# Second and third block of a spectral mixing kernel: first-stage DFT jobs in threes at four places and in pairs at two, in place of pairs at eight

## The chip, the cores and the metric

The kernel runs on all 8 cores of one Trainium2 chip. The time is that of the device in microseconds (us), taken on the slowest core, as a median over runs.

## What is computed

x has the shape (4, 512, 128, 128). The reference transforms it over its last two axes, runs a small complex MLP on a part of the modes, transforms back, mixes the channels and adds x:

```python
Z = jnp.fft.rfft2(x, axes=(-2, -1), norm='ortho')
# Zr, Zi: real and imaginary part with channels split into 8 groups of 64
hr, hi = _complex_linear(Zr, Zi, w1_real, w1_imag, b1_real, b1_imag)
hr, hi = gelu(hr), gelu(hi)
yr, yi = _complex_linear(hr, hi, w2_real, w2_imag, b2_real, b2_imag)
yr, yi = _softshrink(yr, 0.01), _softshrink(yi, 0.01)
# the first 64 x 33 modes are replaced by yr, yi; the others stay Zr, Zi
y = jnp.fft.irfft2(Zr_out + 1j * Zi_out, s=(h, w), axes=(-2, -1), norm='ortho')
y = jnp.einsum('oc,bchw->bohw', fuse_w, y)
return x + y
```

## The kernel before

Each core has one half of the rows of one image. The work falls into a forward part (0 to about 230 us), which is laid out as a list of jobs, and a mixing part behind it, which goes over 16 tiles of 4 rows. The forward part goes over four blocks of 128 channels (`cb` 0 to 3; "second block" is `cb` 1). The stages of a block:

- `s1`, 16 jobs of 8 channels: DFT over the width (line 471; 16 matmuls in the program, 32 in the trace, with weights of 64 columns). Its input is a chunk of x for two jobs, in one of four buffers `xbuf`. The result is copied to `Bw`, one half by ScalarE (line 585), the other by VectorE (line 708).
- `s2`, 5 jobs in blocks 1 to 3: DFT over the height (lines 488, 491), result to `modes`, halves by ScalarE (598, 599) and VectorE (720, 721).
- `l1` and `l2`, 6 jobs each: the two layers of the MLP (line 504). ScalarE applies gelu to l1 (line 604, two instructions) and writes `hid`; for l2 it writes four relus to `shrunk` (line 615), and VectorE makes the soft-shrinkage from them with two subtractions (lines 693, 695).
- `t`, 5 jobs: transposes (line 512), copied to `V` by ScalarE (623, 624) and VectorE (726, 727).
- `i1`, 4 jobs, and `i0`: transform back over the height (lines 540, 517). ScalarE writes `E_hi` (633), VectorE then `E_lo` (703), both go to DRAM (`spill`).
- `i2` and `mix`: transform back over the width, mixing of channels.

All s1 jobs of block cb+1 stand among the jobs of block cb, so that they fill in where the MLP waits for other engines. Where they stand is written out by hand: `MLP_ORDER` (line 48) is the order of s2, l1, l2 and t jobs in blocks 1 to 3, and `S1_PAIR_BEFORE` (line 51) names the jobs ahead of which two s1 jobs are put. `forward_jobs()` (from line 92) builds the list `JOBS`. TensorE, ScalarE and VectorE go through it in this order (the last two through `COPIES`, which differs from it in one place of the last block).

PSUM has four slots of two banks. `slots()` (from line 138) gives them out in turn, so in blocks 1 and 2 a job takes over the slot of the job four places ahead of it. On TensorE each job first waits for its inputs and for the copies that empty its slot, by `wait_for` with `taken(*JOBS[BEFORE[n]])`. For an s1 slot these are the copies of ScalarE and of VectorE, for l1 the gelus, for l2 the relus. SyncE issues the next load of x behind each odd s1 job (line 329, for the last ones line 332), in the order of `JOBS` too; at s2 job 4 of block 2 stand four loads of `et` (line 326).

Of the kernel before, what the change touches and what calls it, by code (L numbers as in the profile page):

```python
# [47 lines left out]
MLP_ORDER = (("s2", 0), ("s2", 1), ("l1", 0), ("s2", 2), ("l1", 1), ("l2", 0), ("s2", 3),  # L48
             ("l1", 2), ("s2", 4), ("l2", 1), ("l1", 3), ("l2", 2), ("l1", 4), ("l2", 3), ("l1", 5),
             ("t", 0), ("t", 1), ("l2", 4), ("l2", 5))  # L50
S1_PAIR_BEFORE = (("s2", 0), ("l1", 1), ("l1", 2), ("l1", 3), ("l1", 4), ("l1", 5))
FIRST_ORDER = (("s1", 8), ("s2", 0), ("s1", 2), ("s2", 1), ("s1", 2), ("l1", 0), ("s2", 2), ("l1", 1), ("l2", 0), ("s1", 2),
               ("l1", 2), ("l2", 1), ("l2", 2), ("s1", 2), ("t", 0), ("next", 2), ("s2", 3), ("s2", 4), ("next", 2), ("l1", 3), ("s2", 5),
               ("next", 2), ("l1", 4), ("l2", 3), ("next", 2), ("l1", 5), ("l2", 4), ("next", 2), ("l2", 5), ("t", 1), ("next", 2))
# [37 lines left out]
def forward_jobs():  # L92

    last = CB - 1
    jobs = []
    first_s1 = iter([("s1", j, 0) for j in range(S1_JOBS)])  # L100

    def last_rows_back(cb):
        return [("i1", 3, cb), ("i0", 0, cb)]

    for cb in range(CB):
        next_s1 = iter([("s1", j, cb + 1) for j in range(S1_JOBS)] if cb < last else [])

        def some_s1(n=1):
            return [job for _, job in zip(range(n), next_s1)]

        for stage, j in FIRST_ORDER if cb == 0 else MLP_ORDER:
            if cb == 0:
                if stage == "s1":
                    jobs += [job for _, job in zip(range(j), first_s1)]
                elif stage == "next":
                    jobs += some_s1(j)
                else:
                    jobs.append((stage, j, cb))
                continue
            if cb == last and (stage, j) in I2_BEFORE:  # L120
                jobs.append(("i2", I2_BEFORE.index((stage, j)), cb))
            if (stage, j) in S1_PAIR_BEFORE:
                jobs += some_s1(2)
            jobs.append((stage, j, cb))
            if cb == last and (stage, j) == ("s2", 0):
                jobs += last_rows_back(cb - 1)
        if cb < last:
            jobs += some_s1(2)
            jobs += [("i1", 0, cb), ("i1", 1, cb), ("t", 2, cb), ("t", 3, cb), ("t", 4, cb)]
            jobs += some_s1(S1_JOBS) + [("i1", 2, cb)] + (last_rows_back(cb) if cb < last - 1 else [])  # L130
        else:
            jobs += [("i1", 0, cb), ("i1", 1, cb), ("t", 2, cb), ("t", 3, cb), ("mix", 0, cb), ("t", 4, cb), ("i1", 2, cb), ("i1", 3, cb)]
            jobs += [("mix_next", 0, cb), ("i0", 0, cb), ("i2", FIRST, cb), ("i2", FIRST + 1, cb), ("mix", 1, cb), ("i2", FIRST + 2, cb)]
            jobs += [("mix_next", 1, cb)] + [("i2", j, cb) for j in range(FIRST + 3, len(AHEAD))]
    return jobs
# [21 lines left out]


JOBS = forward_jobs()
SLOT, BEFORE, I2_SLOTS = slots()  # L160
DONE = {job: n + 1 for n, job in enumerate(JOBS)}
# [687 lines left out]
```

How the kernel before makes its waits and increments, by code:

```python
        def spilled_modes(eng, s):  # L292
            eng.wait_ge(spilled[s % EB], (s // EB + 1) * SPILLS)
# [9 lines left out]
        def tile_in(eng, m):  # L304
            eng.wait_ge(x_in[m % XB], (CB * X_CHUNKS // XB + m // XB + 1) * 16)
# [1 line left out]
        @block.sync  # L308
# [7 lines left out]
            def spill_modes(cb, j, rows, done):  # L316
                s = cb * I1_JOBS + j
                for part, (E, ready) in enumerate(((E_hi, "e_act"), (E_lo, "e_dve"))):
                    sp.wait_ge(evac[ready], s + 1)
                    m, p0, p1 = part * KN + 2 * I1_KW * j, 2 * rows.start, 2 * rows.stop
                    sp.dma_start(spill_store[cb, p0:p1, m:m + 2 * I1_KW, :].rearrange("p m c -> p (m c)"),
                                 E[p0:p1, s % EB, :, :].bitcast(fp32).rearrange("p m c -> p (m c)")).then_inc(done, 16)
# [7 lines left out]
            def load_tile(m):  # L331
                sp.dma_start(xbuf[:, m % XB, :], xp[m, :, :]).then_inc(x_in[m % XB], 16)
            load_chunk(1)
            sp.dma_start(cst[:, SN:NCONST], const[:, SN:NCONST]).then_inc(const_in, 16)
            for q in range(2, XB):
                load_chunk(q)
            for stage, j, cb in JOBS:
                if stage == "s1" and (j + 1) * S1_C % XC == 0:
                    q = cb * X_CHUNKS + (j + 1) * S1_C // XC - 1 + XB
                    sp.wait_ge(job_done, DONE[stage, j, cb])
                    if q < CB * X_CHUNKS:
                        load_chunk(q)
                    else:
```

## Time and profile before

| | |
|---|---|
| median of 3 runs | 477.13 us (476.22 to 492.08) |
| profiled execution | 477.99 us |
| its span on the slowest core | 476.2 us |
| spans of the 8 cores | 471.4 to 476.2 us |
| TensorE (PE) busy | 446.9 us, 94% |
| VectorE (DVE) busy | 293.6 us, 62% |
| ScalarE (ACT) busy | 190.5 us, 40% |
| GpSimd (POOL) busy | 93.1 us, 20% |

The span goes from the first to the last instruction of a core. PE is TensorE, DVE VectorE, ACT ScalarE, SP SyncE. In a timeline a row merges instructions of one kind in a row; an x behind it counts them. Matmuls of 32-bit floats show twice in the trace. The start of a row and that of the next on the same engine give how long a job holds the engine; the duration is a little longer, as instructions overlap. "idle before" names what released the engine.

### The profile page before, as it was taken

To read this page: it belongs to the slowest core of one execution; us is meant where nothing else is said; L and a number is where in the kernel's file an instruction comes from. 1 tells how busy PE (TensorE), PEld (TensorE's weight loads), DVE (VectorE), ACT (ScalarE), POOL (GpSimd) and SP (SyncE) were. 2 spreads that over 40 slices of the span, in tenths; PEclk is the share of its full clock that TensorE was granted. 3 is DMA by queue.
4 is the path that set the end of the run, shared out by engine and by line. 5 is a ranking of instruction groups with operands and counts; after the bars stand their busy time and mean duration, and the time that the engine had idled before them with its cause. 6 is when DMAs were issued, how large, how long until landed. Compare 5 with 4: busy or idle time off the path is not lost.

```text
span 476.2 us, 9827 instructions; the slowest of 8 cores (471.4 to 476.2 us)
## 1 busy us (share of the span) xinstructions
PE 446.9 (94%) x3998; PEld 364.9 (77%) x3998; DVE 293.6 (62%) x594; ACT 190.5 (40%) x368; POOL 93.1 (20%) x93
## 2 busy tenths in 40 slices
PE   2599999899999999999898899999999999999996
PEld 2597887688776887768765688888888888888885
DVE  0124536733569355686568687787777777777762
ACT  1127557435686456864596222212211211211210
POOL 2000000000001000000210244344334334334330
PEclk9989999999999999999999999999999999999999
DMA  7994646996457936786122689977777777764113
GB/s 196 298 321 168 246 151 209 298 339 268 158 198 240 339 154 181 264 274 258 48 65 110 206 223 258 314 257 250 257 242 246 261 269 227 237 217 204 80 54 132
DMA packets 49563, 103.76 MB, mean 218 GB/s; under 512 B 3056, under 2 KB 35824, under 8 KB 41584
## 3 DMA queue, kind: packets, MB, share of 16 engines
q1 hardware_dynamic: 49072, 102.08, 65.0%
q0 software_dynamic: 448, 1.06, 0.9%
q8 instruction: 32, 0.52, 0.5%
q14 instruction: 11, 0.09, 0.1%
HBM read 69.58 MB, written 33.55 MB: 217 GB/s over the span
## 4 chain that ended last, share of the span: by engine, by line
PE 80%; DVE 7%; DMA 5%; ACT 5%; issue 1%; SPq 1%; DVEq 0%
PE ps L448 12%; PE ps L446 12%; PE ps L447 12%; PE ps L504 10%; PE ps L471 9%; PE ps L440 6%; PE ps L488 6%; PE ps L491 6%; PE ps L540 5%; DMA xbuf<-xw 4%; ACT shrunk L615 3%; DVE E_lo L703 2%; PE ps L512 1%; DVE modes L695 1%; ACT E_hi L633 1%; DVE modes L693 1%
## 5 line engine op out<-in xcount | busy, mean ns | idle before, releaser
L446 PE MATMUL ps<-u_hi,fuse_hi 128*128 128x512 f32 x256 | 101.5, 396 | 0.5 <-DVE ot_even L749 0.5
L448 PE MATMUL ps<-u_hi,fuse_lo 128*128 128x512 f32 x256 | 101.2, 395 | 0.0
L447 PE MATMUL ps<-u_lo,fuse_hi 128*128 128x512 f32 x256 | 101.1, 395 | 0.0
L471 PE MATMUL ps<-cst,xbuf 128*64 128x66 f32 x2048 | 72.5, 232 | 16.8 <-DMA xbuf<-xw 13.4
L471 PEld LDWEIGHTS ps<-cst,xbuf 128*64 128x64 f32 x2048 | 67.6, 145 | 25.7 <-issue 19.7
L794 POOL TENSOR_TENSOR u_lo<-modes,u_hi 128x512 fp32r<-128x512 f32 x32 | 41.4, 1293 | 87.4 <-ACT u_hi L571 73.1
L794 POOL TENSOR_TENSOR u_lo<-fuse_raw,u_hi 128x512 fp32r<-128x512 f32 x32 | 41.5, 1297 | 82.8 <-ACT u_hi L571 70.5
L448 PEld LDWEIGHTS ps<-u_hi,fuse_lo 128*128 128x128 f32 x256 | 48.4, 189 | 10.7
L446 PEld LDWEIGHTS ps<-u_hi,fuse_hi 128*128 128x128 f32 x256 | 48.3, 189 | 9.2 <-DVE ot_even L749 0.7
L447 PEld LDWEIGHTS ps<-u_lo,fuse_hi 128*128 128x128 f32 x256 | 48.4, 189 | 8.7 <-issue 0.2
L571 ACT ACTIVATE u_hi<-modes 128x512 fp32r<-128x512 f32 x32 | 20.3, 633 | 80.8 <-DVE modes L676 80.8
L488 PE MATMUL ps<-cst,Bw 128*128 128x128 f32 x262 | 51.1, 277 | 0.8 <-ACT Bw L585 0.6
L571 ACT ACTIVATE u_hi<-fuse_raw 128x512 fp32r<-128x512 f32 x32 | 20.3, 634 | 77.0 <-DVE fuse_raw L676 77.0
L672 DVE SCALAR_TENSOR_TENSOR modes<-ps,e,xbuf 128x128 f32<-128x128 f32 x128 | 36.0, 344 | 22.7 <-PE ps L440 22.7
L491 PE MATMUL ps<-cst,Bw 128*128 128x128 f32 x256 | 49.5, 274 | 0.0
L672 DVE SCALAR_TENSOR_TENSOR fuse_raw<-ps,e,xbuf 128x128 f32<-128x128 f32 x128 | 36.0, 344 | 21.0 <-PE ps L440 20.9
L693 DVE TENSOR_TENSOR modes<-shrunk,modes 128x704 f32<-128x704 f32 x24 | 21.4, 893 | 44.5 <-ACT shrunk L615 44.5
L615 ACT ACTIVATE shrunk<-ps,shrink_b 128x352 f32<-128x352 f32 x96 | 45.0, 566 | 3.3 <-PE ps L504 3.0
L440 PEld LDWEIGHTS ps<-g_parts,et 128*128 128x128 f32 x256 | 39.4, 192 | 8.0 <-issue 2.6
L440 PE MATMUL ps<-g_parts,et 128*128 128x256 f32 x256 | 41.8, 287 | 2.2 <-DMA et<-spill 2.2
L488 PEld LDWEIGHTS ps<-cst,Bw 128*128 128x128 f32 x262 | 40.3, 191 | 3.4 <-ACT Bw L585 0.7
L708 DVE COPY Bw<-ps 128x264 f32<-128x264 f32 x64 | 25.7, 428 | 26.3 <-PE ps L471 25.8
(56 smaller groups left out, 518.3 us busy)
## 6 DMA issues: line engine op xcount, KB each, us to landing
xbuf<-xw SPq DMA_DIRECT2D x31, 1024.0 KB, 7.1
et<-spill SPq DMA_DIRECT2D x64, 256.0 KB, 5.5
xbuf<-xp SPq DMA_DIRECT2D x16, 1024.0 KB, 9.5
out<-ot_even SPq DMA_DIRECT2D x8, 1024.0 KB, 7.4
spill<-E_hi SPq DMA_DIRECT2D x14, 512.0 KB, 6.2
spill<-E_lo SPq DMA_DIRECT2D x14, 512.0 KB, 7.4
out<-modes SPq DMA_DIRECT2D x7, 1024.0 KB, 7.4
xbuf<-xw SPq DMA_DIRECT2D x2, 512.0 KB, 7.9
```

What stands on the lines that cost most here:

```text
L440: last = mm(i2_out(m, k)[:, h, :, :], et[m % ETB][:, h, k * P:(k + 1) * P], g_parts[:, :, :], start=True, stop=True)
L446: mm(mix_out(o), w_hi, u_hi[m % 2][:, k, :], start=(k == 0), stop=False)
L447: mm(mix_out(o), w_hi, u_lo[m % 2][:, k, :], start=False, stop=False)
L448: return mm(mix_out(o), w_lo, u_hi[m % 2][:, k, :], start=False, stop=(k == CB - 1))
L471: last = mm(bank(n, i // 4)[h0:h0 + H // 2, (i % 4) * SN:(i % 4 + 1) * SN], xc[:, q % XB, c0 + i, h0:h0 + H // 2], f_w, start=True, stop=True)
L488: last = mm(o, re, f_hr, start=True, stop=real_only)
L491: last = mm(o, im, f_hi, start=False, stop=True)
L504: last = mm(bank(n, i)[:, 0:LN], mlp_w[:, cb % 2, layer + parts[i][0], :], src[i], start=True, stop=True)
L571: copy(u_hi[m % 2][:, k, :], u[m % 2][:, k, :], ACT.Copy).then_inc(uhi_ready, 1)
L615: last = copy(shrunk[:, j % 2, sign, i, :], bank(n, i)[:, 0:LN], ACT.Relu, scale=1.0 - 2 * sign, bias=shrink_b[:, sign, g:g + 1])
L672: last = nc.vector.scalar_tensor_tensor(rows[:, h, :], i2_out(m, k)[:, h, 0, :], e0[:, k, m * TH + h:m * TH + h + 1], x_in_tile[:, h, :], ...
L794: nc.gpsimd.tensor_tensor(u_lo[m % 2][:, k, :], u[m % 2][:, k, :], u_hi[m % 2][:, k, :].bitcast(fp32), ALU.subtract).then_inc(ulo_ready, 1)
```

## The change

In blocks 1 and 2 the s1 jobs of the next block are put ahead of fewer jobs: two ahead of s2.0 as before, three ahead of l1.1, three ahead of l1.3, three ahead of l1.5, and three ahead of i1.0; the last two stay behind t.4. Block 0 keeps its order. The line numbers of the changed kernel are one lower from line 122 on.

```diff
-S1_PAIR_BEFORE = (("s2", 0), ("l1", 1), ("l1", 2), ("l1", 3), ("l1", 4), ("l1", 5))
+S1_BEFORE = {("s2", 0): 2, ("l1", 1): 3, ("l1", 3): 3, ("l1", 5): 3}
...
-            if (stage, j) in S1_PAIR_BEFORE:
-                jobs += some_s1(2)
+            jobs += some_s1(S1_BEFORE.get((stage, j), 0))
             jobs.append((stage, j, cb))
...
         if cb < last:
-            jobs += some_s1(2)
+            jobs += some_s1(2 if cb == 0 else 3)
```

TensorE in the second block, from l1.2 to i1.1, before. `modes,mlp_w` is l1, `hid,mlp_w` is l2, `cst,xbuf` is s1 (x32 are two jobs), `cst,modes` is t, `V,cst` is i1:

```order
L504 MATMUL ps<-modes,mlp_w 128x352 x2
L488 MATMUL ps<-cst,Bw 128x128
L504 MATMUL ps<-hid,mlp_w 128x352 x2
L471 MATMUL ps<-cst,xbuf 64x66 x32
L504 MATMUL ps<-modes,mlp_w 128x352 x2
L504 MATMUL ps<-hid,mlp_w 128x352 x2
L471 MATMUL ps<-cst,xbuf 64x66 x32
L504 MATMUL ps<-modes,mlp_w 128x352 x2
L504 MATMUL ps<-hid,mlp_w 128x352 x2
L471 MATMUL ps<-cst,xbuf 64x66 x32
L504 MATMUL ps<-modes,mlp_w 128x352 x2
L512 MATMUL ps<-cst,modes 128x128 x16
```

The same place in the changed kernel, up to i1.0 and i1.1:

```order
L503 MATMUL ps<-modes,mlp_w 128x352 x2
L487 MATMUL ps<-cst,Bw 128x128
L503 MATMUL ps<-hid,mlp_w 128x352 x2
L470 MATMUL ps<-cst,xbuf 64x66 x48
L503 MATMUL ps<-modes,mlp_w 128x352 x2
L503 MATMUL ps<-hid,mlp_w 128x352 x2
L503 MATMUL ps<-modes,mlp_w 128x352 x2
L503 MATMUL ps<-hid,mlp_w 128x352 x2
L470 MATMUL ps<-cst,xbuf 64x66 x48
L503 MATMUL ps<-modes,mlp_w 128x352 x2
L511 MATMUL ps<-cst,modes 128x128 x16
L503 MATMUL ps<-hid,mlp_w 128x352 x4
```

Three s1 jobs (x48) now stand ahead of l1.3 and of l1.5, and none ahead of l1.4; what followed l2.4 and l2.5 as two s1 jobs is now three.

VectorE at the same place, before, from l2.1's subtractions to those of l2.4; `Bw<-ps` are the s1 copies, `modes<-shrunk,modes` begins the subtractions of an l2, `V<-ps` are t:

```order
L693 TENSOR_TENSOR modes<-shrunk,modes 128x2x352
L695 TENSOR_TENSOR modes<-modes,shrunk 128x2x352
L708 COPY Bw<-ps 128x66x4 x2
L693 TENSOR_TENSOR modes<-shrunk,modes 128x2x352
L695 TENSOR_TENSOR modes<-modes,shrunk 128x2x352
L708 COPY Bw<-ps 128x66x4 x2
L693 TENSOR_TENSOR modes<-shrunk,modes 128x2x352
L695 TENSOR_TENSOR modes<-modes,shrunk 128x2x352
L708 COPY Bw<-ps 128x66x4 x2
L726 COPY V<-ps 64x8x64
L727 COPY V<-ps 64x8x64
```

And in the changed kernel:

```order
L692 TENSOR_TENSOR modes<-shrunk,modes 128x2x352
L694 TENSOR_TENSOR modes<-modes,shrunk 128x2x352
L707 COPY Bw<-ps 128x66x4 x3
L692 TENSOR_TENSOR modes<-shrunk,modes 128x2x352
L694 TENSOR_TENSOR modes<-modes,shrunk 128x2x352
L692 TENSOR_TENSOR modes<-shrunk,modes 128x2x352
L694 TENSOR_TENSOR modes<-modes,shrunk 128x2x352
L707 COPY Bw<-ps 128x66x4 x3
L725 COPY V<-ps 64x8x64
L726 COPY V<-ps 64x8x64
```

The subtractions of l2.2 and l2.3 now follow each other, with the copies of s1.8 to s1.10 behind both.

## Rows read from the trace of the kernel before

**Rows 1.** The page, part 1: busy time, share of the span and instructions of each engine.

```profile
PE 446.9 (94%) x3998; PEld 364.9 (77%) x3998; DVE 293.6 (62%) x594; ACT 190.5 (40%) x368; POOL 93.1 (20%) x93
```

**Rows 2.** Busy time by stretches, second and third block; with granted clock, DMA share, GB/s.

```profile
102.00:161.00 59.00, 57.81 (x744) 46.11 (x743) 33.68 (x52) 37.81 (x76) 2.40 (x6) 1.00 0.69 243
161.00:220.00 59.00, 57.94 (x702) 46.49 (x701) 35.45 (x52) 36.46 (x75) 1.11 (x4) 1.00 0.73 242
```

**Rows 3.** Waits of PE, 102 to 161 us: total us, times, longest.

```profile
PE ps L471 <- DVE E_lo L703: 0.4, 1, 0.4
PE ps L471 <- DVE V L727: 0.4, 1, 0.4
PE ps L540 <- DVE V L727: 0.3, 1, 0.3
```

**Rows 4.** Timeline of PE in the second block: start us, us, engine, line, operation.

```profile
124.00 1.35 PE L504 MATMUL ps<-hid,mlp_w 128*128 128x352 f32 x4
125.28 2.09 PE L471 MATMUL ps<-cst,xbuf 128*64 128x66 f32 x64
127.30 1.45 PE L504 MATMUL ps<-modes,mlp_w 128*128 128x352 f32 x4
128.59 1.35 PE L504 MATMUL ps<-hid,mlp_w 128*128 128x352 f32 x4
...
136.46 1.45 PE L504 MATMUL ps<-modes,mlp_w 128*128 128x352 f32 x4
137.75 2.10 PE L512 MATMUL ps<-cst,modes 128*128 128x128 f32 x16
139.68 2.53 PE L504 MATMUL ps<-hid,mlp_w 128*128 128x352 f32 x8
...
144.16 3.70 PE L540 MATMUL ps<-V,cst 128*128 128x512 f32 x8
```

**Rows 5.** Timeline of PE in the first block: three s1 jobs in a row.

```profile
80.03 3.02 PE L471 MATMUL ps<-cst,xbuf 128*64 128x66 f32 x96
```

**Rows 6.** Timeline of ACT in the second block.

```profile
125.39 1.89 ACT L615 ACTIVATE shrunk<-ps,shrink_b 128x352 f32<-128x352 f32 x4
127.15 0.69 ACT L585 ACTIVATE Bw<-ps 128x264 f32<-128x264 f32 x2
128.79 1.00 ACT L604 ACTIVATE hid<-ps,mlp_b 128x352 f32<-128x352 f32 x2 [0.95 <-PE ps L504]
129.97 1.89 ACT L615 ACTIVATE shrunk<-ps,shrink_b 128x352 f32<-128x352 f32 x4 [0.18 <-PE ps L504]
...
137.95 1.00 ACT L604 ACTIVATE hid<-ps,mlp_b 128x352 f32<-128x352 f32 x2 [0.94 <-PE ps L504]
138.84 0.58 ACT L623 ACTIVATE V<-ps 64x512 f32<-64x512 f32 x1
...
141.26 3.67 ACT L615 ACTIVATE shrunk<-ps,shrink_b 128x352 f32<-128x352 f32 x8
```

**Rows 7.** Timeline of DVE in the second block.

```profile
127.31 0.89 DVE L693 TENSOR_TENSOR modes<-shrunk,modes 128x704 f32<-128x704 f32 x1 [2.64 <-ACT shrunk L615]
...
129.16 0.77 DVE L708 COPY Bw<-ps 128x264 f32<-128x264 f32 x2
...
143.19 0.89 DVE L693 TENSOR_TENSOR modes<-shrunk,modes 128x704 f32<-128x704 f32 x1 [1.34 <-ACT shrunk L615]
...
144.97 0.89 DVE L693 TENSOR_TENSOR modes<-shrunk,modes 128x704 f32<-128x704 f32 x1
...
146.82 0.77 DVE L708 COPY Bw<-ps 128x264 f32<-128x264 f32 x2
147.51 1.22 DVE L703 TENSOR_TENSOR E_lo<-ps,E_hi 128x1024 fp32r<-128x1024 f32 x1
148.96 1.23 DVE L703 TENSOR_TENSOR E_lo<-ps,E_hi 128x1024 fp32r<-128x1024 f32 x1 [0.24 <-ACT E_hi L633]
```

**Rows 8.** DMA issues of x chunks: KB each, median us from issue to landing.

```profile
xbuf<-xw SPq DMA_DIRECT2D x31, 1024.0 KB, 7.1
```

## The prediction

> **What bounds the kernel now.** I read the page first: TensorE is busy 94% of the span [rows 1], so a turn in the middle of the program pays only as far as it moves TensorE. Then the stretches of the second block (102 to 161 us) and the third (161 to 220), which are the two that the change touches: in each TensorE is busy about 57.8 of 59 us, and its clock is granted in full [rows 2]. Then TensorE's own waits in the second block: three, together 1.1 us, all behind VectorE at the block's end, where one E_lo and two V copies release it [rows 3]. The middle of the block, where the change is, has none. So two things can happen there: TensorE's work gets cheaper, or a wait arises that wasn't there. Last the three engines' timelines over that middle [rows 4, 6, 7], to see how far each PSUM slot is from being late. I call jobs as the code does, with the block left out: s1.8 is s1 job 8 of the next block, which stands in this one.
>
> **What the change removes.** A block has 8 groups of s1 jobs before and 6 after; the jobs are the same 16. Moved in the second and third block: s1.4, s1.5, s1.8, s1.9, s1.11 relative to the MLP jobs. What a group costs beyond its jobs is read so. From one l2 to the next there are 4.59 us (124.00 to 128.59) [rows 4], in which stand one pair, one l1 and one l2. Two l jobs more in a row cost 2.53 - 1.35 = 1.18 each [rows 4]: 2.36. An s1 job more costs 3.02 for three less 2.09 for two, 0.93 [rows 4, 5]: 1.86. That leaves 0.37 per group, of which I take 0.35 (the rows are rounded). Two groups fewer make -0.70 us per block, all of it on TensorE and nothing beside it, -1.4 us over two blocks.
>
> The Trainium skill (TensorEngine Tiling (Array Packing), Tiling Modes) says that a change of tiling mode drains TensorE, and these s1 matmuls load 64 columns among jobs of 128. This trace agrees, by the 0.37 us of the paragraph above; whether it is a drain or something else, no row here tells.
>
> **What the change adds.** There are four PSUM slots, taken in turn, so each job waits for the copies of the job four places ahead. Before, between l1.2 and t.0 the pattern was s1, s1, l1, l2, and the slot of an s1 pair was taken over by the next s1 pair, that of an l2 by the next l2. Now an s1 slot is taken over by l2.2 (that of s1.5), t.0 (of s1.8) and i1.1 (of s1.11), and each of these copies on VectorE stands behind the subtraction pair of an l2, which itself waits for four relus on ScalarE. I follow this chain in the second block with spacings from the rows. The case with the least cover is a release by VectorE: copy 0.43 us (two take 0.77 [rows 7]), and I take 0.10 us from its end to TensorE's start (in the block's three waits the gap is of that order or less; bounded by 0 below and by the whole 0.3 us of the shortest such wait above [rows 3]).
>
> 1. l2.1 now starts one group and one job earlier: 124.00 - 0.35 - 0.93 = 122.72 [rows 4]. (The first triple brings s1.4 ahead of l1.1; s1.5 goes behind l2.1.)
> 2. Its relus start 1.39 later (124.00 to 125.39), its subtractions 1.92 after that (125.39 to 127.31), the s1.5 copy 1.85 after that (127.31 to 129.16) [rows 6, 7]: 127.88. Plus 0.53: l2.2 can start at 128.41. TensorE is there at 122.72 + 1.28 + 2.95 + 1.29 = 128.24 [rows 4, 5]. **Wait 0.17.**
> 3. l2.2's relus start 1.38 later, at 129.79. Then 1.76 until ScalarE takes l1.4 (125.39 to 127.15), 0.89 for that gelu pair (137.95 to 138.84), and l2.3's relus start at 132.44; subtractions 134.36, copy of s1.8 136.21, t.0 at 136.74 [rows 6, 7]. TensorE is there at 128.41 + 1.18 + 1.18 + 1.28 + 2.95 + 1.29 = 136.29. **Wait 0.45.** This is what the missing s1 pair between l2.2 and l1.4 does: two relu sets come in a row, with a gelu pair between.
> 4. From t.0 to ScalarE's copies 1.09 (137.75 to 138.84), to the eight relus 2.42 (to 141.26), to the second subtraction pair 3.71 (to 144.97), to the next copy 1.85 (to 146.82) [rows 6, 7]: 145.81, plus 0.53: i1.1 can start at 146.34. TensorE: t.0 to i1.0 was 6.41 (137.75 to 144.16), now 0.93 more, so i1.0 at 144.08; i1.1 follows after 1.72 [rows 4], at 145.80. **Wait 0.54.** i1.0 itself waits for l2.5's relus, which end at 140.24 + 3.67 = 143.91 [rows 6]: free, by 0.17.
> 5. Before, i1.1 started at 144.16 + 1.72 = 145.88. Now 146.34: **+0.46 us**. As a sum: -0.70 + 0.17 + 0.45 + 0.54 = +0.46. From i1.1 on the path is E_hi, E_lo, V copies, whose ends already release TensorE [rows 3, 7], so the delay goes through undiminished.
>
> What I cost at nothing: l1.3 behind l2.1's relus (they end at 126.0, it starts at 126.9), l1.5 behind l2.3's (134.3 against 135.0); s1.10 behind the gelus of l1.4; s1.13 behind l2.4's relus. Beside i1.0, the nearest has 0.6 us; if ScalarE ran that much later they would join the chain. The third block shows the same lengths and busy times as the second [rows 2], and everything after it is bound by TensorE [rows 1, 2], so I take the same twice: +0.9 us. The profiled execution, 477.99 us, would be 478.9. The three runs have a median of 477.13, and against that I predict 478.0.
>
> What the row shows of VectorE's queue: l2.1's subtractions begin at 127.31, and the s1 copies behind them at 129.16, with no gap, though ScalarE took its halves of the same jobs at 127.15 [rows 6, 7]. The Trainium skill (PSUM — Partial Sum Buffer, Engine vs sequencer instructions) says that ScalarE's and VectorE's queues are strictly first in, first out. By that rule, and the trace agrees, the three waits stand; if a copy could pass the subtractions, only the -1.4 us would be left.
>
> **DMA.** The loads of x keep their order, but the load behind s1.5 is issued later and now stands in the third block behind four et loads. Chunk 6 of the next block is loaded after s1.5 (ends about 125.0) and read by s1.12 (about 142.0): 17 us, where a load lands in 7.1 [rows 8]. The others have more. Cost 0; the next section has the price if the cover goes.
>
> **Rivals.**
> - **The waits don't arise.** The chains in 2 to 4 rest on differences of 0.2 to 0.5 us at the end of sums of some 20 us. If copies come free in time, -1.4 us: 475.7. For it: the first wait is a mere 0.17. Against: 3 and 4 are anchored on spacings that repeat in each group. Chance 0.15.
> - **The waits are dearer.** Six releases (three per block) at 0.3 us more each than I take, or l1.5 and i1.0 waiting too: +0.9 + 1.8, some 479.8. For it: ScalarE has only 0.6 us per two groups to spare. Chance 0.20.
> - **Slower for real: late x.** If the load behind s1.5 landed after s1.12 is due, TensorE would stand idle, in both blocks. It decides from a landing of 17 us. To lose over 2% (9.5 us) it would need 17 + 4.8 = 22 us twice, three times the median; time 487. For it: 243 GB/s in this stretch and the et loads ahead [rows 2]; against: 10 us of cover. Chance 0.02.
> - My forecast: 0.63.
>
> **How the numbers follow.** The forecast's own spread and the first two rivals reach from 475.7 to 479.8; with some tenths for how a median of a few runs moves (476.22 to 477.13 here) the range is 475.3 to 480.4, and leaves out the late x. A difference under 2% is about what can't be told from no change here. Faster by over 2% would need 9.5 us, and all that can be removed is 1.4: 0.01. Slower by over 2% is the third rival: 0.02. Within 2%: 0.97.
>
> **What would show it.** Right: in the second block TensorE's waits before t.0 and i1.1, each 0.4 to 0.6 us, and a small one before l2.2, each released by a VectorE copy of Bw; no other group turns; the block's length 59.5 in place of 59.0; the same in the third. The removal is right if l2.1 starts about 1.28 us earlier after the block's start. Wrong: no waits and blocks of 58.3 us (first rival), waits on ScalarE's relus, or any wait of s1 on DMA.

## The result, and the profile after

The changed kernel took 479.21 us as a median of 13 runs, the kernel before, run beside it, 477.01 us. The ratio is 1.0042 with a 95% interval of 1.0029 to 1.0055: about 2.0 us slower, no difference by the bound of 2%. In six of its 13 executions, and in five of the other kernel's, the cores of one or both dies ran at a lower clock; the ratio is taken from the others alone, the two medians from all. Predicted were 478.0 us and +0.9 us. In a later comparison on another chip the same kernel came out at 1.0017 (1.0001 to 1.0032), +0.8 us.

The profiled execution took 477.70 us, its slowest core (core 1) a span of 475.9 us. That this span is shorter than before says nothing: how late a core gets to the end of the first block differs from core to core by some 4 us (87.4 to 91.2 us in the kernel before, at TensorE's wait for E_lo). The change is to be read from one landmark to the next. First TensorE's waits in the second block, core 1; this answers to [rows 3], the line numbers being one lower:

```profile
PE ps L490 <- issue: 0.9, 1, 0.9
PE ps L470 <- DVE E_lo L702: 0.4, 1, 0.4
PE ps L539 <- issue: 0.4, 1, 0.4
PE ps L470 <- DVE V L726: 0.4, 1, 0.4
PE ps L539 <- DVE V L726: 0.3, 1, 0.3
PE ps L511 <- issue: 0.2, 1, 0.2
```

The three old waits are unchanged. New are 0.2 us ahead of t.0 (L511), 0.4 us within the i1 jobs, which is i1.1 (L539), and 0.9 us in an s2 job (L490), which is the first one of the third block. "issue" means that the profile shows no releaser. Where they stand, and the wait before l2.2 that the view does not count, is seen in the timeline of PE, core 1, which answers to [rows 4]:

```profile
120.37 1.35 PE L503 MATMUL ps<-hid,mlp_w 128*128 128x352 f32 x4
121.65 3.02 PE L470 MATMUL ps<-cst,xbuf 128*64 128x66 f32 x96
124.60 1.45 PE L503 MATMUL ps<-modes,mlp_w 128*128 128x352 f32 x4
126.07 1.42 PE L503 MATMUL ps<-hid,mlp_w 128*128 128x352 f32 x4
127.33 1.35 PE L503 MATMUL ps<-modes,mlp_w 128*128 128x352 f32 x4
128.51 1.35 PE L503 MATMUL ps<-hid,mlp_w 128*128 128x352 f32 x4
129.79 3.02 PE L470 MATMUL ps<-cst,xbuf 128*64 128x66 f32 x96
132.74 1.45 PE L503 MATMUL ps<-modes,mlp_w 128*128 128x352 f32 x4
134.38 1.94 PE L511 MATMUL ps<-cst,modes 128*128 128x128 f32 x16 [0.20 <-issue]
136.16 2.53 PE L503 MATMUL ps<-hid,mlp_w 128*128 128x352 f32 x8
138.62 3.02 PE L470 MATMUL ps<-cst,xbuf 128*64 128x66 f32 x96
141.65 1.98 PE L539 MATMUL ps<-V,cst 128*128 128x512 f32 x4
144.01 1.96 PE L539 MATMUL ps<-V,cst 128*128 128x512 f32 x4 [0.38 <-issue]
```

From l1.3 to l2.2 there are 124.60 to 126.07, 1.47 us, where an l1 behind s1 took 1.29 before [rows 4]: 0.18 us of waiting with no mark, as a matmul's own duration covers it. From l2.1 to i1.1 there are 120.37 to 144.01, 23.64 us; the prediction's steps give 146.34 - 122.72 = 23.62. The prediction's sign for the removal holds too: counted from the wait for E_lo in the first block (91.23 on core 2 before, 88.88 here), l2.1 started 32.77 us in and starts 31.49 in, 1.28 us earlier. One thing is different from its steps: the three s1 jobs ahead of i1.0 take 3.03 us (138.62 to 141.65), where the other triples take 2.95, and i1.0 starts 0.06 us after the end of ScalarE's relus of l2.5 (141.59, the end of a row of 3.67 us from 137.92). By this it waits there for some 0.08 us, in no list of waits. The copies of VectorE that release l2.2, t.0 and i1.1, same core, answering to [rows 7]:

```profile
125.53 1.11 DVE L707 COPY Bw<-ps 128x264 f32<-128x264 f32 x3
129.45 0.89 DVE L692 TENSOR_TENSOR modes<-shrunk,modes 128x704 f32<-128x704 f32 x1 [2.81 <-ACT shrunk L614]
...
132.12 0.89 DVE L692 TENSOR_TENSOR modes<-shrunk,modes 128x704 f32<-128x704 f32 x1 [0.85 <-ACT shrunk L614]
133.05 0.89 DVE L694 TENSOR_TENSOR modes<-modes,shrunk 128x704 f32<-128x704 f32 x1
133.86 1.10 DVE L707 COPY Bw<-ps 128x264 f32<-128x264 f32 x3
...
143.47 1.11 DVE L707 COPY Bw<-ps 128x264 f32<-128x264 f32 x3
```

Each copy begins where a subtraction pair ends, and TensorE goes on 0.52 to 0.54 us after the copy begins (133.86 to 134.38, 143.47 to 144.01, 125.53 to 126.07): the 0.43 of the copy and the 0.10 that I had taken.

The length of a block I measure as the distance from TensorE's wait for E_lo in one block to the same wait in the next. From the first block to the second this is 59.00 to 59.02 us before and 59.45 to 59.49 after, on all eight cores. From the second to the third it is 59.01 us before (59.02 on one core). After, it depends on the core:

| core | 0 | 1 | 2 | 3 | 4 | 5 | 6 | 7 |
|---|---|---|---|---|---|---|---|---|
| us | 60.02 | 60.59 | 59.44 | 59.76 | 59.46 | 59.46 | 59.45 | 59.49 |

Five cores show +0.43 to +0.48, the prediction's +0.46 of one block. The other three have more, and theirs lies where the order of jobs was not touched, in the s2 job that opens the third block (on core 3 it is 0.3 us and only seen from start to start). Timeline of core 1 there:

```profile
159.45 0.28 PE L490 MATMUL ps<-cst,Bw 128*128 128x128 f32 x1
160.59 0.19 PEld L490 LDWEIGHTS ps<-cst,Bw 128*128 128x128 f32 x1 [1.05 <-issue]
160.59 0.38 PE L490 MATMUL ps<-cst,Bw 128*128 128x128 f32 x1 [0.86 <-issue]
```

A job is cut in the middle, after one of the two passes that the trace shows of a 32-bit matmul; its inputs are there, nobody else is waited for, and still TensorE does nothing for 0.9 us. This I had not foreseen. What stands near it is the DMA. Busy time by stretches (PE, PEld, DVE, ACT, POOL, then granted clock, DMA share, GB/s), for the kernel before, core 2:

```profile
136.00:141.00 5.00, 5.00 (x44) 3.83 (x40) 4.41 (x7) 4.01 (x9) 0.00 (x0) 1.00 0.66 228
141.00:146.00 5.00, 5.00 (x74) 3.27 (x73) 3.57 (x6) 4.47 (x11) 0.55 (x1) 1.00 0.19 52
146.00:151.00 5.00, 4.59 (x49) 3.35 (x49) 4.69 (x7) 4.08 (x6) 1.08 (x4) 1.00 0.95 342
```

And after, core 1, which is about 2 us ahead:

```profile
134.00:139.00 5.00, 4.80 (x37) 3.52 (x38) 3.73 (x7) 4.44 (x9) 0.00 (x0) 1.00 0.48 188
139.00:144.00 5.00, 4.63 (x96) 3.20 (x91) 4.06 (x6) 3.77 (x10) 0.55 (x1) 1.00 0.45 149
144.00:149.00 5.00, 4.58 (x44) 3.35 (x46) 3.72 (x5) 3.64 (x6) 0.17 (x2) 1.00 0.97 308
```

The load behind s1.11, issued at 136.6 before, is issued at 139.8 now, and the next one, behind s1.13, at 144.3 before and at 141.7 now: 7.7 us lay between the two, now 1.9. Before, the DMA engines had emptied (0.19) when the spills began; after, they had not, and the spills land later, by the page: median 9.1 and 11.5 us for E_hi and E_lo, where the page of before has 6.2 and 7.4.

### The profile page after: what moved, and what is told of

Same layout as the page of the kernel before. It is cut to its first block, busy times and chain, and to the rows that moved or that the text cites. A ratio compares the mean times of both kernels' runs of the same rounds, so it can differ in the third digit from the quotient of the medians.

```text
span 475.9 us, 9831 instructions; the slowest of 8 cores (472.1 to 475.9 us)
## 1 busy us (share of the span) xinstructions
PE 444.7 (93%) x3998; PEld 362.3 (76%) x3998; DVE 293.5 (62%) x594; ACT 190.4 (40%) x368; POOL 92.9 (20%) x93
## 4 chain that ended last, share of the span: by engine, by line
PE 81%; DVE 7%; ACT 5%; DMA 4%; issue 2%; SPq 1%; DVEq 0%
PE ps L445 12%; PE ps L447 12%; PE ps L446 12%; PE ps L503 10%; PE ps L470 10%; PE ps L439 6%; PE ps L487 6%; PE ps L490 6%; PE ps L539 6%; DMA xbuf<-xw 3%; ACT shrunk L614 3%; DVE E_lo L702 2%; PE ps L511 1%; DVE modes L694 1%; ACT E_hi L632 1%
## 5 line engine op out<-in xcount | busy, mean ns | idle before, releaser
L470 PE MATMUL ps<-cst,xbuf 128*64 128x66 f32 x2048 | 69.5, 228 | 16.6 <-DMA xbuf<-xw 13.2
L470 PEld LDWEIGHTS ps<-cst,xbuf 128*64 128x64 f32 x2048 | 65.4, 142 | 24.2 <-issue 17.7
L490 PE MATMUL ps<-cst,Bw 128*128 128x128 f32 x256 | 49.7, 274 | 0.9 <-issue 0.9
## 6 DMA issues: line engine op xcount, KB each, us to landing
spill<-E_lo SPq DMA_DIRECT2D x14, 512.0 KB, 11.5
```

Of the source, the lines that this page charges most:

```text
L470: last = mm(bank(n, i // 4)[h0:h0 + H // 2, (i % 4) * SN:(i % 4 + 1) * SN], xc[:, q % XB, c0 + i, h0:h0 + H // 2], f_w, start=True, stop=True)
L490: last = mm(o, im, f_hi, start=False, stop=True)
```

## The experiments

Two theories. **W**: the +0.46 per block are the three waits of TensorE for slots whose copies stand behind VectorE's subtractions, less what two groups fewer save. **I**: the gap in s2.0 of the third block comes from the DMA engines being full at the end of the second. Their rivals are named in the expectations.

The first four ran on a chip on which the clock was not granted in full: the core means are 0.93 to 0.97, the kernel before took 494.94 us there, and the intervals are about 0.35% to each side. Their times decide nothing, and with a slower TensorE the waits shrink too; I use them only for where waits stand. The next four ran on a second chip with the clock at 0.99 and above, the last three on a third with such a clock. "Distance" is that of the two waits for E_lo, from the second block to the third.

### VectorE's copies first

```diff
 COPIES.insert(COPIES.index(("t", 3, CB - 1)) + 1, ("i1", 1, CB - 1))
+DVE_COPIES = list(COPIES)
+for block in (1, 2):
+    for s1_job, l2_job in ((5, 1), (8, 3), (11, 5)):
+        DVE_COPIES.remove(("s1", s1_job, block + 1))
+        DVE_COPIES.insert(DVE_COPIES.index(("l2", l2_job, block)), ("s1", s1_job, block + 1))
...
-            for job in COPIES:
+            for job in DVE_COPIES:
```

> The changed kernel, but in the second and third block VectorE takes the copy of s1.5 ahead of l2.1's subtractions, that of s1.8 ahead of l2.3's and that of s1.11 ahead of l2.5's. Theory W (the loss is the three slot waits behind VectorE's subtractions, 1.16 us per block): the waits before l2.2, t.0 and i1.1 go, each block is 58.3 us where the changed one has at least 59.45 and the one before 59.01, and over two blocks 2.3 us are gained on the changed kernel: about 1.4 us faster than the kernel before if nothing else is lost (ratio 0.997), 0.4 to 0.9 us faster if the gap of TensorE in s2.0 of the third block (0.3 to 1.1 us, waiting for nothing that the profile shows) stays. Rival S (the subtractions, held up by a copy, become late themselves): waits of i1.0 or of t.2 on L692/L694, no gain. Theory I (the gap comes from DMA traffic that now comes in a heap at the end of the second block): the gap in s2.0 of the third block is still there on some cores, since the loads are issued as late.

Measured on the first chip: ratio 1.0015 (0.9983 to 1.0047), nothing decided in time; no wait before l2.2, t.0 or i1.1 on any core. So it was run again:

> The same edit as in the first run of VectorE's order, on a chip whose clock is hopefully granted in full. Theory W: no waits before l2.2, t.0 and i1.1; the distance from E_lo's release in the second block to that in the third is 58.31 us on cores without another gap (59.45 in the changed kernel, 59.01 in the one before); ratio to the kernel before 0.997 if nothing else is lost, 0.998 to 0.999 if a gap in s2.0 of the third block stays. Theory I: such a gap of 0.3 to 1.1 us on some cores.

Measured: 475.14 us against 476.49, ratio 0.9974 (0.9962 to 0.9987), 1.2 us faster than the kernel before. The distance is 58.20 to 58.22 on all eight cores. No core has the gap in s2.0, here or in the first run, where theory I expected it. Timeline of VectorE, slowest core:

```profile
124.63 0.43 DVE L712 COPY Bw<-ps 128x264 f32<-128x264 f32 x1 [1.59 <-PE ps L475]
125.46 0.89 DVE L697 TENSOR_TENSOR modes<-shrunk,modes 128x704 f32<-128x704 f32 x1 [0.40 <-ACT shrunk L619]
...
132.71 0.42 DVE L712 COPY Bw<-ps 128x264 f32<-128x264 f32 x1
133.64 0.89 DVE L697 TENSOR_TENSOR modes<-shrunk,modes 128x704 f32<-128x704 f32 x1 [0.51 <-ACT shrunk L619]
...
142.83 0.43 DVE L712 COPY Bw<-ps 128x264 f32<-128x264 f32 x1
143.18 0.88 DVE L697 TENSOR_TENSOR modes<-shrunk,modes 128x704 f32<-128x704 f32 x1
...
145.86 1.23 DVE L707 TENSOR_TENSOR E_lo<-ps,E_hi 128x1024 fp32r<-128x1024 f32 x1 [0.19 <-ACT E_hi L637]
```

The first two copies fill time in which VectorE waited for the relus anyway: it still idles 0.40 and 0.51 us before the subtractions. The third, of s1.11, holds l2.5's subtractions up by some 0.35 us (142.83 to 143.18), but behind them E_lo still waits 0.19 us for ScalarE's E_hi, so nothing comes of it. Theory W stands, rival S falls. TensorE's part, same core:

```profile
126.38 1.45 PE L508 MATMUL ps<-modes,mlp_w 128*128 128x352 f32 x4
127.67 1.35 PE L508 MATMUL ps<-hid,mlp_w 128*128 128x352 f32 x4
...
134.26 1.45 PE L508 MATMUL ps<-modes,mlp_w 128*128 128x352 f32 x4
135.55 1.91 PE L516 MATMUL ps<-cst,modes 128*128 128x128 f32 x16
137.30 2.53 PE L508 MATMUL ps<-hid,mlp_w 128*128 128x352 f32 x8
```

l1.3 to l2.2 and l1.5 to t.0 are both 1.29 again. The two t jobs take 1.75 us (135.55 to 137.30), where before they took 1.93 (137.75 to 139.68) [rows 4]: there, t.1 had waited for the copy of s1.10, which VectorE began at 138.21 and which took 0.42, as the kernel before's timeline around 138.8 shows.

```profile
138.21 0.42 DVE L708 COPY Bw<-ps 128x264 f32<-128x264 f32 x1
...
138.78 1.06 PE L512 MATMUL ps<-cst,modes 128*128 128x128 f32 x8
```

That wait of some 0.18 us was in the kernel before and in no list of waits. With it gone, and with the 0.08 us that i1.0 now waits, a block comes out at 58.20 and not at the 58.31 expected.

### One copy alone

The same edit with `((11, 5),)` in place of the three pairs.

> The changed kernel, with VectorE's copy of s1.11 alone ahead of l2.5's subtractions in the second and third block. Theory W with terms that add: the wait before i1.1 (0.38 as the profile counts it, 0.54 by the sum) goes, those before l2.2 and t.0 stay; distance of the E_lo releases 58.9 on cores without another gap; ratio to the kernel before 1.000. Rival A (the waits hide one another, as the first sets the next): less than 0.3 us gained, distance 59.2 or more.

Measured: distance 58.82 to 58.85 on all cores, ratio 0.9994 (0.9979 to 1.0009). Of the 1.25 us between 59.45 and 58.20 this one copy gives back 0.61, the other two 0.64. The terms add; rival A falls. The wait before t.0 is still there (core 7):

```profile
133.10 1.45 PE L508 MATMUL ps<-modes,mlp_w 128*128 128x352 f32 x4
134.75 1.94 PE L516 MATMUL ps<-cst,modes 128*128 128x128 f32 x16 [0.20 <-issue]
...
142.01 3.70 PE L544 MATMUL ps<-V,cst 128*128 128x512 f32 x8
```

### Threes in one block

```diff
+S1_PAIRS = {("s2", 0): 2, ("l1", 1): 2, ("l1", 2): 2, ("l1", 3): 2, ("l1", 4): 2, ("l1", 5): 2}
+THREES = 1
...
-            jobs += some_s1(S1_BEFORE.get((stage, j), 0))
+            jobs += some_s1((S1_BEFORE if cb == THREES else S1_PAIRS).get((stage, j), 0))
...
-            jobs += some_s1(2 if cb == 0 else 3)
+            jobs += some_s1(3 if cb == THREES else 2)
```

> Threes in the second block only, the third as before. Theory W: +0.46 us from the waits there. Theory I: the gap in s2.0 of the third block is there on some cores, since the loads and spills of the second block's end are as in the changed kernel: another 0.3 to 1.1 us on these, so +0.5 to +1.5 us on the slowest core (ratio 1.001 to 1.003). Rival P (the gap comes from the third block's own changed program): no gap, +0.46.

Measured, on the first chip: 1.0022 (0.9985 to 1.0059). The wait before i1.1 (0.3 to 0.4) is listed on five cores and that before t.0 (0.2) on two, in the second block alone; on the other three none is listed (two of them had a granted clock of 0.81 there). No gap in s2.0.

With `THREES = 2`:

> Threes in the third block only, the second as before. Theory W: +0.46 us, waits before t.0 and i1.1 of the third block. Theory I: no gap in s2.0 of the third block; total +0.5 us (ratio 1.001). Rival P: gaps of 0.3 to 1.1 us in s2.0 of the third block, total +0.8 to +1.5.

Measured: 1.0004 (0.9966 to 1.0043). The same waits (i1.1 on four cores, t.0 on two) appear in the third block alone. So each block makes its own waits; of their size and of the gap these two runs say nothing, since the clock was too low.

### The loads late, in the old order

The kernel before, with SyncE holding two loads per block:

```diff
-                    sp.wait_ge(job_done, DONE[stage, j, cb])
+                    sp.wait_ge(job_done, DONE[LATE.get((j, cb), (stage, j, cb))])
...
+            LATE = {(9, 2): ("l2", 3, 1), (11, 2): ("l2", 5, 1), (9, 3): ("l2", 3, 2), (11, 3): ("l2", 5, 2)}
```

> The kernel before, with all engines' work in its old order, but the loads of x behind s1.9 and s1.11 held until l2.3 and l2.5 of the second and third block, as late as in the changed kernel. Theory I: gaps of 0.3 to 1.1 us in s2.0 of the third block on some cores, no waits in the middle of the blocks, blocks else 59.01; +0.3 to +1.1 us on the slowest core (ratio 1.0005 to 1.0025). Rival P or chance: no gap, ratio 1.000.

Measured on the first chip: 0.9993 (0.9958 to 1.0027), no gap. Again, on the second:

> The kernel before with the late loads behind s1.9 and s1.11, as in the first run of it. Theory I: gaps of 0.3 to 1.1 us in s2.0 of the third block on some cores, distance 59.01 on the others, ratio 1.0005 to 1.0025. Rival P: no gap, 59.01 on all cores, ratio 1.000.

Measured: 1.0003 (0.9988 to 1.0017), distances of 59.00 and 59.01 on all cores, no gap. The loads were about as late as in the changed kernel: that behind s1.11 was issued 8.0 us ahead of the wait for E_lo (core 4), where the changed kernel has 8.5 and the one before 13.7. In the form in which I had stated it, theory I failed here: these two loads being late do not by themselves make the gap in a profile of eight cores.

### Half of the loads

The changed kernel with less to load:

```diff
-                sp.dma_start(xbuf[:, q % XB, :], xw[q, :, :]).then_inc(x_in[q % XB], 16)
+                n = XC * H // 2 if 24 <= q < 28 else XC * H
+                sp.dma_start(xbuf[:, q % XB, 0:n], xw[q, :, 0:n]).then_inc(x_in[q % XB], 16)
```

> The changed kernel, with the four chunks of x that are issued at the end of the second block (chunks 24 to 27) loaded by half; the other half of these buffers keeps old data, so s1 of the fourth block computes with wrong rows. Theory I: 2 MB less at the time of the heap, no gap in s2.0 of the third block on any core, the distance between the E_lo releases is 59.45 on all eight; 0.3 to 1.1 us faster than the changed kernel, ratio to the kernel before 1.002. Rival P (the place in the program makes the gap): gaps of 0.3 to 1.1 us stay on some cores, the time as for the changed kernel.

Measured: distances 59.43 to 59.48 on all eight cores, no gap, as theory I has it; the ratio is 1.0023 (1.001 to 1.0036), where it has 1.002. The gain of 0.3 to 1.1 us on the changed kernel, which it has too, is not seen in the medians (477.94 us against 477.34 of the run that follows). To tell it from chance there is the changed kernel on the same chip:

> The changed kernel once more, beside the others on one chip. Theory W: distance 59.45 on cores without a gap. Theory I: gaps in s2.0 of the third block on some of the eight cores again; ratio 1.003 to 1.005. Rival P and chance: the gaps were one execution's, and the ratio is 1.002.

Measured: 477.34 us against 476.49, ratio 1.0017 (1.0001 to 1.0032). One core of eight has the gap (0.59 us, distance 60.32), the others have 59.43 to 59.52. The ratio is that of the rival. Against three of eight in the first profile and one of eight here, "none of eight" with half loads is no proof by itself; the packets at the end of this section add to it.

### More traffic

To force the point, two copies of 1 MB from DRAM to DRAM, ahead of the spills of the second block:

```diff
                 elif stage == "i1" and cb < FIRST:
+                    if (j, cb) == (0, 1):
+                        for n in range(2):
+                            sp.dma_start(unused[n], xw[24 + n, :, :]).then_inc(extra_in, 16)
```

> The changed kernel, and ahead of the first spill of the second block two more copies of 1 MB from x to a DRAM tensor that nobody reads. Theory I (the gap in s2.0 of the third block comes from DMA engines that are full at the end of the second block): gaps there on more than half of the cores, up to some us. Rival P (chance, or the place in the program alone): gaps on 1 to 3 of 8 cores, of at most 1.1 us, as in the two profiles of the changed kernel. Waits for s1's chunks (DMA) or for the spills can come beside it; only gaps that wait for nothing the profile shows count.

Measured, in four executions: ratio 1.0133 (1.0098 to 1.0168). All eight cores have the gap in s2.0, of 2.8 to 4.4 us. Waits of PE on the slowest core, 145 to 175 us:

```profile
PE ps L494 <- issue: 4.4, 1, 4.4
PE ps L474 <- DVE E_lo L706: 0.4, 1, 0.4
PE ps L543 <- issue: 0.4, 1, 0.4
...
```

The kernel loses more than these gaps. The distance on this core is 65.63 us, 6.2 more than 59.45, where the gap is 4.4: behind it the granted clock is at the lower of its two levels, 1.2 in place of 2.4 GHz, and the stretch right after reads

```profile
165.00:168.00 3.00, 3.00 (x15) 3.00 (x16) 0.00 (x0) 0.00 (x0) 0.73 (x1) 0.50 1.07 205
```

so that the matmuls of s2.0 go on at 0.43 us for two where they took 0.22. Seven of the eight cores show such a stretch at the end of the gap; the shorter gaps of the changed kernel, 0.3 to 1.1 us, have none.

The same in the old order:

> The kernel before with the same two copies at the same place. Theory I: gaps in s2.0 of the third block on several cores, though the order of jobs is the old one. Rival P: none, as without the copies.

Measured, in four executions: ratio 1.0078 (1.0049 to 1.0106). Gaps of 2.2 to 3.8 us on four cores, 0.2 on a fifth, none there on the other three (one of them has a gap of 0.4 us in an s1 job at 186.9 us). So DMA traffic at the end of the second block makes the gap, in either order, and the changed order is nearer to it: all eight cores against five. Rival P falls.

What is it that TensorE waits for? In the changed kernel with more traffic, core 4, TensorE stops after 160.14 and goes on at 164.84:

```profile
160.14 0.28 PE L494 MATMUL ps<-cst,Bw 128*128 128x128 f32 x1
164.84 0.58 PE L494 MATMUL ps<-cst,Bw 128*128 128x128 f32 x1 [4.43 <-issue]
```

The DMA view of 161 to 163 us has a packet of the instruction queue, and those of 149 to 161 have none:

```profile
q8 instruction: 1, 0.02, 4.3%
```

On core 0 it is the same: a gap of 4.2 us that ends at 163.3, a packet of this queue that starts at 160.5. The packets' own records settle more. This is the time, in us, from the wait for E_lo in the second block to the end of the next packet of this queue (16 KB each), for every core of the nine profiles at full clock; an asterisk marks the cores with the gap:

| core | 0 | 1 | 2 | 3 | 4 | 5 | 6 | 7 |
|---|---|---|---|---|---|---|---|---|
| kernel before | 7.0 | 5.5 | 7.2 | 6.0 | 6.2 | 5.5 | 8.6 | 5.8 |
| loads late, old order | 6.8 | 8.6 | 5.3 | 8.1 | 6.5 | 7.8 | 7.3 | 6.3 |
| copies first | 8.8 | 5.8 | 6.9 | 6.4 | 6.1 | 6.2 | 5.6 | 8.9 |
| one copy first | 8.6 | 9.2 | 8.6 | 7.4 | 9.6 | 7.6 | 8.4 | 7.5 |
| changed | 10.3* | 10.7* | 6.4 | 10.0* | 8.2 | 5.6 | 8.9 | 9.4 |
| changed, again | 10.5* | 9.8 | 8.4 | 6.3 | 9.2 | 9.0 | 7.6 | 5.4 |
| changed, half loads | 6.7 | 5.3 | 6.8 | 5.7 | 5.4 | 5.6 | 6.4 | 5.3 |
| changed, more traffic | 14.2* | 12.8* | 13.1* | 13.4* | 14.4* | 14.0* | 13.1* | 12.7* |
| before, more traffic | 13.8* | 9.5 | 12.4* | 7.2 | 13.1* | 10.2* | 12.9* | 8.9 |

Every core whose packet ends 10.0 us or more after the wait has the gap, and none below that has it. The gap stands at the same matmul on all cores of a kernel, the 20th of s2.0 in the trace of the changed order and the 21st in that of the old one. In the 16 cases that the profile lists TensorE goes on 1.2 to 1.5 us after the packet's end. So TensorE waits for what this packet brings, by all signs its own next instructions; the packet does not name its engine, so this last part is read from the timing. Data traffic moves the packet: in the changed order half of the loads bring it to 5.3 to 6.8 us, 2 MB more to 12.7 to 14.4. Why the changed order alone brings it to 10 us on some cores, and the old one with loads as late does not, stays open.

## Why the prediction was right, and where it was not

- **What bounds.** TensorE, with the shift going through to the end: right. What a variant gains or loses in two blocks shows up in the time: with the copies first 2 x -0.81 by the trace and -1.2 us measured (-0.6 to -1.8 by the interval), in the changed kernel 2 x 0.44 and +0.8 on the chip with few gaps.
- **What the change removes.** The groups were sized right: l2.1 starts 1.28 us earlier, which is the 0.35 of one group and the 0.93 of one job. The block without the three waits measured 58.20 against 59.01, -0.81 and not -0.70. What was missed are two short waits: some 0.18 before t.1, which the change takes away, and some 0.08 before i1.0, which it brings. The first was overlooked by reading "the middle of the block has none" from a view that leaves out short waits.
- **The three waits.** Sized at 0.17, 0.45 and 0.54, together 1.16; measured are 0.18 (1.47 less 1.29), 0.35 (132.74 to 134.38, less 1.29) and 0.61, and 0.11 in small pieces at l2.2 and t.1: 59.45 against 58.20 is 1.25. The places and the cause were right, and so was the chain: 23.62 against 23.64 us from l2.1 to i1.1. The net of a block was sized +0.46 and measured +0.44. That it comes out so near is in part luck, as the removal and the waits were each undersized by about 0.1.
- **What was costed at nothing.** l1.3, l1.5, s1.10 and s1.13: no waits there. That held. i1.0 was to be free by 0.17 and waits some 0.08.
- **DMA: "Cost 0".** This step failed. It asked only if a chunk of x lands before s1 needs it, which it does, and not what else goes through full DMA engines, such as the instruction packets. The gap in s2.0 of the third block (about 0.3 to 1.1 us on four of the sixteen cores in two profiles, none in that of the kernel before) is outside all of its steps. It is the likely reason that the first comparison shows +2.0 us in place of +0.9, since the slowest of eight cores sets the time; the second shows +0.8. How often the gap falls on the slowest core was not measured, so how the 1.1 us split between it and chance stays open.
- **Rivals.** "The waits don't arise" is what the copies-first version makes true: the prediction has -1.4 us for it, -1.2 was measured. "Dearer releases" was wrong in its mechanism, as the three waits have the size that was taken, though its number (+2.7) is nearer to the first comparison than the forecast. Late x: no wait of s1 for DMA in the two blocks.

The Trainium skill (PSUM — Partial Sum Buffer, Engine vs sequencer instructions) has VectorE's queue strictly first in, first out. The runs agree: with the copies ahead of the subtractions in that queue, and nothing else changed, the kernel went from 1.0017 to 0.9974 of the kernel before.

## What to carry to other kernels

Before putting more jobs of one kind in a row, follow each PSUM slot to the instruction that will empty it and see what stands ahead of that on its engine; a copy behind a long dependent operation is late even on an engine that is idle 40% of the time. The repair can be in the other engine's order: copies whose input is there go ahead of work that still waits. And when a change shifts loads, look at whether they run into the next burst, not only at whether they land in time.

## What the runs showed of the hardware that was not expected

- A burst of DMA can stop TensorE in the middle of a job that has all its inputs: 0.3 to 1.1 us on some cores in the changed kernel, 2.8 to 4.4 us on all eight with 2 MB more. It goes on 1.2 to 1.5 us after a packet of the instruction queue has ended, and has the gap only where that packet ends 10.0 us or more behind the block's wait for E_lo.
- Behind a stop of TensorE of 4.4 us the granted clock was 0.50 from 165 to 168 us, and the block lost another 1.7 us.
- A merged row of the timeline can hide a wait of up to some 0.18 us: 16 t matmuls with 1.93 us to the next job before, 1.75 us without the wait, and "idle" in neither.
- A group of s1 jobs fewer is worth some 0.35 us of TensorE, as sized from the rows.
